# An attention stage rewritten from steps of two head pairs to slots of one pair

### Which function is being tuned?

```python
q = (x @ wq + bq).reshape(b, t, h, hd).transpose(0, 2, 1, 3)
k = (x @ wk + bk).reshape(b, t, h, hd).transpose(0, 2, 1, 3)
v = (x @ wv + bv).reshape(b, t, h, hd).transpose(0, 2, 1, 3)
scores = jnp.einsum('bhqd,bhkd->bhqk', q, k) * SCALE
probs = jax.nn.softmax(scores, axis=-1)
attn = jnp.einsum('bhqk,bhkd->bhqd', probs, v)
return attn.transpose(0, 2, 1, 3).reshape(b, t, d) @ wo + bo
```

### What does the change do?

A step of two pairs becomes two slots of one pair. In a slot TensorE issues the scores of one pair, the two maxima matmuls of one tile, at most one or two units of other work, and last the values of the slot two back, which are those of one pair (two heads) in place of four. The query and key projections come in pieces of 256 columns in place of 512, the values' input transposes and the other units get slots of their own, the shifts' layout in memory is turned so that the two heads of a pair come first, and some orders on GpSimd, VectorE and the DMA queue follow. `MLEAD`, the number of maxima tiles ahead of the first scores, goes from 40 to 44.

```diff
-QSTEPS = HALVES * AT
-MLEAD = MTILES + 8
-TAIL = 12
+QSLOTS = 2 * HALVES * AT
+OSLOTS = 2 * AT
+MLEAD = MTILES + 12
+VLAG = 2
+TAIL = 24
...
-        M2 = [sb(f"M2{n}", [P, 4, AT, HALVES]) for n in range(2)]
+        M2 = [sb(f"M2{n}", [P, 2, 2, AT, HALVES]) for n in range(2)]
...
-                if s < STEPS:
-                    if s >= PBUF // 2:
-                        a.wait_ge(pv_done, s - PBUF // 2 + 1)
-                    for pair in range(2):
-                        A.activation(PB[(s * 2 + pair) % PBUF][:, :], take("S", s, pair)[:, :],
-                                     ACT.Exp, scale=SCALE).then_inc(ring_read, 1)
+                if p < SLOTS_ALL:
+                    if p >= PBUF:
+                        a.wait_ge(pv_done, p - PBUF + 1)
+                    A.activation(PB[p % PBUF][:, :], take("S", p)[:, :], ACT.Exp, scale=SCALE
+                                 ).then_inc(ring_read, 1)
...
-                    _, b, g, n, m = name
+                    _, b, g, n, m, x = name
                     read("T", b, g, KD - 1)
                     bank = put(*name)
                     for k in range(KD):
-                        ins = T.matmul(bank[:, 0:GROUP], (WQ, WK)[n][:, k, m * P:(m + 1) * P],
-                                       HT[:, k, :], start=(k == 0), stop=(k == KD - 1))
+                        ins = T.matmul(bank[:, 0:256], (WQ, WK)[n][:, k, m * P:(m + 1) * P],
+                                       HT[:, k, x * 256:(x + 1) * 256], start=(k == 0), stop=(k == KD - 1))
...
-                for j in range(4):
+                for e in range(2):
+                    j = 2 * pair + e
                     head = quad * 4 + j
                     ins = T.matmul(PO[32 * j:32 * j + VW, :],
                                    VS[b % 2][:, kt, head * VW:(head + 1) * VW],
-                                   PB[(s * 2 + j // 2) % PBUF][:, j % 2 * GROUP:(j % 2 + 1) * GROUP],
-                                   start=(kt == 0),
-                                   stop=(kt == AT - 1))
+                                   PB[p % PBUF][:, e * GROUP:(e + 1) * GROUP],
+                                   start=(kt == 0), stop=(kt == AT - 1))
                 ins.then_inc(pv_done, 1)
...
-            for s in range(STEPS + TAIL):
-                if s < STEPS:
-                    for pair in range(2):
-                        scores(s, pair)
-                        w = MLEAD + 2 * s + pair
-                        if w < MTILES * BATCH * QUADS:
-                            maxima(w)
-                if 0 < s <= STEPS:
-                    with_values(s - 1)
-                for name in extra_units(s):
-                    unit(name)
+            for p in range(SLOTS_ALL + TAIL):
+                if p < SLOTS_ALL:
+                    scores(p)
+                at = p - VLAG
+                if p + MLEAD < MTILES * BATCH * QUADS:
+                    maxima(p + MLEAD)
+                for name in extra_units(p):
+                    unit(name)
+                if 0 <= at < SLOTS_ALL:
+                    with_values(at)
```

More of the change, by code:

```diff
@@ L1618, with extra_units @@
 SROW = 3 * AH_DIM
-QSTEPS = HALVES * AT
-BSTEPS = QUADS * QSTEPS
-STEPS = BATCH * BSTEPS
+QSLOTS = 2 * HALVES * AT
+BSLOTS = QUADS * QSLOTS
+SLOTS_ALL = BATCH * BSLOTS
+OSLOTS = 2 * AT
 MTILES = 2 * AT * HALVES
-MLEAD = MTILES + 8
-TAIL = 12
-def extra_units(s):
+MLEAD = MTILES + 12
+VLAG = 2
+TAIL = 24
+def extra_units(p):
     found = []
-    b, r = divmod(s, BSTEPS)
-    q, k = divmod(s + 4, QSTEPS)
+    b, r = divmod(p, BSLOTS)
+    q, k = divmod(p + 9, QSLOTS)
     if k == 0 and 0 < q < BATCH * QUADS:
         found += [("SH", q)]
-    if 9 <= s <= STEPS + 1 and s % AT == 1:
-        n = s // AT - 1
-        found += [("OT", n // HALVES, n % HALVES)]
+    n, k = divmod(p - VLAG - 1, OSLOTS)
+    if k == 0 and 0 < n <= BATCH * QUADS * HALVES:
+        found += [("OT", (n - 1) // HALVES, (n - 1) % HALVES)]
     if b + 1 < BATCH:
[L1639 to L1652, removed]
+        for g, at in ((0, r - 12), (1, r - 50)):
+            if at in (0, 2):
+                found += [("T", b + 1, g, at // 2)]
+            if 4 <= at < 20 and at % 2 == 0:
+                f = (at - 4) // 2
+                found += [("F", b + 1, g, f // 4, f // 2 % 2, f % 2)]
+            if 20 <= at < 28 and at % 2 == 0:
+                found += [("V", b + 1, g, (at - 20) // 2)]
+    if b < BATCH:
+        if r in (118, 120, 122, 124):
+            found += [("AT", b, (r - 118) // 2)]
+        if r in (121, 123, 125, 127):
+            found += [("Y", b, (r - 121) // 2)]
+    if b:
+        if r in (7, 11, 15, 19):
+            found += [("AT", b - 1, GT + (r - 7) // 4)]
+        if r in (9, 13, 17, 21):
+            found += [("Y", b - 1, GT + (r - 9) // 4)]
     return found
@@ L1733, in attention_stage @@
             ring += [("T", 0, g, k) for k in range(KD)]
-            ring += [("F", 0, g, n, k) for n in range(2) for k in range(KD)]
+            ring += [("F", 0, g, n, k, x) for n in range(2) for k in range(KD) for x in range(2)]
             ring += [("V", 0, g, c) for c in range(GT)]
@@ L1737, in attention_stage @@
         ring += [("SH", 0)]
-        for s in range(STEPS + TAIL):
-            if s < STEPS:
-                ring += [("S", s, pair) for pair in range(2)]
-                mring += [("M", w, e) for w in range(MLEAD + 2 * s, MLEAD + 2 * s + 2)
-                          for e in range(2) if w < MTILES * BATCH * QUADS]
-            for name in extra_units(s):
+        for p in range(SLOTS_ALL + TAIL):
+            if p < SLOTS_ALL:
+                ring += [("S", p)]
+            if p + MLEAD < MTILES * BATCH * QUADS:
+                mring += [("M", p + MLEAD, e) for e in range(2)]
+            for name in extra_units(p):
                 (mring if name[0] == "OT" else ring).append(name)
@@ L1770, in keep_qk @@
                 sp.wait_ge(lo_ready, (n_th + 1) * 2 * KD)
-                sp.wait_ge(ring_read, seat["F", b, g, 1, KD - 1] + 1)
+                sp.wait_ge(ring_read, seat["F", b, g, 1, KD - 1, 1] + 1)
                 cols = slice(g * GROUP, (g + 1) * GROUP)
@@ L1782, in fill_slice @@
                 if b:
-                    last = (b - 1) * BSTEPS + (quad + 1) * QSTEPS - 1
-                    sp.wait_ge(ring_read, seat["S", last, 1] + 1)
+                    last = (b - 1) * BSLOTS + (quad + 1) * QSLOTS - 1
+                    sp.wait_ge(ring_read, seat["S", last] + 1)
                 else:
@@ L1799, in place_shift @@
                 sp.wait_ge(ring_read, seat["SH", q] + 1)
-                sp.dma_start(shift_rows[q % 2].rearrange("c e t x -> (c e t) x"),
+                quad = q % QUADS
+                sp.dma_start(shift_rows[q % 2].rearrange("e c t x -> (e c t) x"),
                              SHF[q % 2][:, :].bitcast(F32)).then_inc(sh_out, 16)
                 sp.wait_ge(sh_out, 16 * (q + 1))
-                quad = q % QUADS
+                if q >= 1:
+                    sp.wait_ge(sh_in, 32 * q)
                 for e in range(2):
@@ L1806, in place_shift @@
                     sp.dma_start(QS[at:at + 1, 2 * quad:2 * quad + 2, :].bitcast(F32),
-                                 shift_rows[q % 2, :, e, :, :].rearrange("c t x -> c (t x)")
+                                 shift_rows[q % 2, e, :, :, :].rearrange("c t x -> c (t x)")
                                  .unsqueeze(0)).then_inc(sh_in, 16)
-                sp.wait_ge(sh_in, 32 * (q + 1))
             keep_qk(0, 0)
@@ L1832, in _ @@
                 sp.wait_ge(slice_in[quad], 16 * SLICE_DMAS * BATCH)
+            sp.wait_ge(sh_in, 32 * BATCH * QUADS)
         @block.gpsimd
@@ L1864, in low_parts @@
                     for k in range(KD):
-                        g_.wait_ge(ring_read, seat["F", b, g, n, k] + 1)
+                        g_.wait_ge(ring_read, seat["F", b, g, n, k, 1] + 1)
                         G.tensor_tensor(LO[n][:, k, :], F[n][:, k, :],
@@ L1896, in _ @@
                 value_bias(0, g)
-            for b in range(BATCH):
+            for b in range(BATCH + 1):
                 more = b + 1 < BATCH
@@ L1901, in _ @@
                 if b:
+                    output_bias(b - 1, 0)
+                    add_x(b - 1, 0)
+                if more:
+                    low_parts(b + 1, 0)
+                if b:
                     output_bias(b - 1, 1)
+                if more:
+                    value_bias(b + 1, 0)
+                    normed_x(b + 1, 1)
+                if b:
                     add_x(b - 1, 1)
                 if more:
-                    low_parts(b + 1, 0)
-                    value_bias(b + 1, 0)
-                    normed_x(b + 1, 1)
                     low_parts(b + 1, 1)
                     value_bias(b + 1, 1)
[L1910 to L1913, removed]
             g_.wait_ge(x_done, BATCH * HALVES)
@@ L1947, in maxima @@
                     v.wait_ge(m_full, u + 1)
```

(67 more changed lines are left out.)

### Where does the old version spend its time?

How to read it: one execution, slowest core, us unless ns; L and a number is a source line. 1 busy time by engine, 2 the same in 40 slices (tenths; PEclk the granted TensorE clock), 3 DMA queues, 4 the chain that set the end, 5 groups by cost and what they waited for, 6 DMA issues and landing times. The chain is left out here.

```text
span 3069.4 us, 37810 instructions
## 1 busy us (share of the span) xinstructions
PE 2481.5 (81%) x11576; PEld 1433.7 (47%) x11577; DVE 1491.4 (49%) x3179; ACT 1082.8 (35%) x1795; POOL 811.3 (26%) x1026
## 2 busy tenths in 40 slices
PE   8999999999688898048898889799997506999990
PEld 4666656666545777023333333333332503666650
DVE  4444444544531333728677578568781511222226
ACT  3333333333212121221666566566666101111112
POOL 2234323333352333140201310420202162222112
PEclk9999999999599999565999899899999557999995
DMA  8930000000220222325032031122100421111114
GB/s 214 174 4 0 0 0 0 0 0 0 74 76 34 85 87 88 111 86 70 29 70 42 28 70 26 23 75 39 22 1 1 167 84 61 45 45 46 45 45 165
DMA packets 136142, 171.30 MB, mean 56 GB/s; under 512 B 37976, under 2 KB 107960, under 8 KB 136056
## 3 DMA queue, kind: packets, MB, share of 16 engines
q1 hardware_dynamic: 123000, 134.48, 20.1%
q0 software_dynamic: 13056, 35.73, 3.3%
HBM read 92.24 MB, written 78.00 MB: 55 GB/s over the span
## 5 line engine op out<-in xcount | busy, mean ns | idle before, releaser
L1948 DVE TENSOR_REDUCE at_M<-at_MRING 128x1 f32<-128x512 f32 x1024 | 636.0, 682 | 282.7 <-PE at_MRING L2152 281.5
L2059 ACT ACTIVATE at_PB<-at_RING 128x1024 f32<-128x1024 f32 x512 | 495.7, 1022 | 155.8 <-PE at_RING L2165 152.5
L2152 PE MATMUL at_MRING<-at_KS,at_QS 48*128 48x512 f32 x1024 | 349.6, 458 | 81.7 <-DVE at_M L1948 59.0
L2181 PE MATMUL at_PO<-at_PB,at_VS 128*17 128x512 f32 x2048 | 275.6, 610 | 0.2
L2165 PE MATMUL at_RING<-at_QS,at_KS 49*128 49x512 f32 x1024 | 242.9, 471 | 25.5 <-ACT at_HI L2020 16.7
L2152 PEld LDWEIGHTS at_MRING<-at_KS,at_QS 48*128 48x128 f32 x1024 | 153.7, 198 | 214.3 <-DVE at_M L1948 179.8
L1319 ACT ACTIVATE ex_SG<-ex_PGA 128x176 f32<-128x176 f32 (+1 forms) x146 | 66.7, 457 | 527.7 <-PE ex_PGA L1369 527.7
L1342 DVE TENSOR_TENSOR ex_HH<-ex_SG,ex_PUP 128x176 f32<-128x176 f32 (+1 forms) x146 | 74.8, 512 | 364.7 <-PE ex_PUP L1369 364.7
L1369 PE MATMUL ex_PGA<-moe_WU,ex_XT 128*128 x584 | 203.3, 471 | 18.1 <-issue 10.5
L1409 PE MATMUL ex_PY<-moe_WD,ex_HT 128*128 (+1 forms) x864 | 211.2, 381 | 0.0
L2165 PEld LDWEIGHTS at_RING<-at_QS,at_KS 49*128 49x128 f32 x1024 | 98.6, 188 | 226.9 <-ACT at_PB L2059 115.7
(11 more groups left out here) (258 smaller groups left out, 3969.5 us busy)
## 6 DMA issues: line engine op xcount, KB each, us to landing
ex_XG<-routed_rows SPq DMA_DIRECT2D x160, 128.5 KB, 2.1
routed_rows<-mb_EMPTY SPq DMA_DIRECT2D x80, 256.0 KB, 8.7
cb_GY<-expert_rows SPq DMA_DIRECT2D x32, 512.0 KB, 5.0
at_QS<-qk_rows SPq DMA_DIRECT2D x96, 128.0 KB, 5.3
at_KS<-qk_rows SPq DMA_DIRECT2D x96, 128.0 KB, 8.5
qk_rows<-at_HI SPq DMA_DIRECT2D x16, 512.0 KB
qk_rows<-at_LO SPq DMA_DIRECT2D x16, 512.0 KB
moe_WU<-in_up SPq DMA_DIRECT2D x8, 1024.0 KB
```

Source lines behind the costliest of these rows:

```text
L1948: V.tensor_reduce(M2[q % 2][:, 2 * pair + e, qt, half:half + 1], MRING[u % NM][:, :], AX.X, ALU.max).then_inc(m_read, 1)
L2059: A.activation(PB[(s * 2 + pair) % PBUF][:, :], take("S", s, pair)[:, :], ACT.Exp, scale=SCALE).then_inc(ring_read, 1)
L2152: T.matmul(mput("M", w, e)[:, :], QS[rows, 2 * quad + pair, qt * P:(qt + 1) * P], KS[rows, 2 * quad + pair, half * GROUP:(half + 1) * GROU ...
L2181: ins = T.matmul(PO[32 * j:32 * j + VW, :], VS[b % 2][:, kt, head * VW:(head + 1) * VW], PB[(s * 2 + j // 2) % PBUF][:, j % 2 * GROUP:(j % ...
```

### How long did it take before?

| | |
|---|---|
| median of 3 runs | 3073.94 us (3073.39 to 3074.57) |
| the profiled execution's own time | 3071.34 us |
| its span | 3069.4 us |
| TensorE matmul (PE) busy in the span | 2481.5 us, 81% |
| VectorE (DVE) busy | 1491.4 us, 49% |
| ScalarE (ACT) busy | 1082.8 us, 35% |
| score matmuls of attention, first to last start | 1440.5 to 2354.5 us |
| maxima matmuls (L2152), x1024, busy | 349.6 us |
| score matmuls (L2165), x1024, busy | 242.9 us |
| value matmuls (L2181), x2048, busy | 275.6 us |
| exponentials on ScalarE (L2059), x512, busy | 495.7 us, mean 1022 ns |
| maxima on VectorE (L1948), x1024, busy | 636.0 us, mean 682 ns |

### Did it help?

Change in run time: +2.3%.

The changed kernel takes 3146.89 us (median of 4 runs, 3139.52 to 3147.62) against 3073.66 us before: a ratio (of the runs' means) of 1.0233, with a 95% interval of 1.0215 to 1.025. By the medians it is 73 us slower. The profiled execution spans 3144.5 us against 3069.4 us.

The account below looks back on a forecast made before the run. TensorE and VectorE were taken to share the limit. TensorE's 512 slots of 1.65 us make 845 us, 97 us above the 748 us of 256 steps; other effects about cancel, giving 3170 us, range 3105 to 3205 us.

Parts of the forecast that it names:

- The main cause: TensorE's value matmuls: a call of two heads still needs both passes, about 0.98 us, with half the array's columns empty.
- The slot: TensorE's slot without other units: 0.34, 0.33 and 0.98 us make 1.65 us; 512 slots take 845 us, 97 us above 748.
- VectorE stops being a limit: VectorE's four reductions would have 3.30 us where they had 2.92 us, so they would no longer limit.
- The step that was mis-sized: the other units: Spreading other units may save a few microseconds of buffer waits; eight additional projection pieces per token group may cost as much.
- The strongest way to the other side: Two heads' four value passes run in one round, about 0.54 us; time falls some 108 us to 2966 us; faster: 0.13.

### Why was the prediction right, and where its sum was off?

The prediction was 3170 us (3105 to 3205 us), slower; measured were 3146.89 us. The direction and the mechanism held, and two terms of the sum were too dear.

**The main cause.** The values of two heads, issued as one call, hold TensorE as long as those of four, and the change issues twice as many calls. A call of two heads takes 0.97 us in the kernel after, one of four 0.98 us before, and when one head of each pair was left out the call still took 0.96 us. With this part of the change alone, put into the kernel before, the kernel went from 3074.17 to 3162.21 us (+88 us). With it alone undone in the changed kernel, the time fell from 3146.89 to 3033.52 us (-113 us). That the empty columns are what is lost, and not something in each call, shows where the two heads were spread over all four column groups, 256 queries in each: the same number of calls took 0.56 us each and the kernel 2977.67 us.

This agrees with the Trainium skill, "TensorEngine Tiling (Array Packing)", section "Theoretical Speedup", by which a dimension of at most 32 allows a tiling factor of 4 and a speedup of up to 4 times: four heads of 17 columns each took 0.98 us, one took 0.96 us. The Trainium skill's page "TensorE: Matmul & The Clock Gate", Part 3, section "Measured speedup vs the span model", has each further tile add only about 4 ns, which makes 12 ns from one head to four, an estimate by that page; the trace, read to 0.01 us, shows about 20 ns, and it decides for this case.

**The slot.** The prediction added 0.34, 0.33 and 0.98 us to 1.65 us a slot, 845 us for 512 slots, 97 us above the 748 us of 256 plain steps of 2.92 us. Measured were 1.63 to 1.64 us a slot, so 835 to 840 us, or 87 to 92 us above. With the split alone put into the kernel before, a plain step (one without other units) took 3.27 us in place of 2.92 us and the kernel 88 us more, which bears this term out.

**VectorE stops being a limit.** This held. Over the whole loop, from 1430 us of the span on, TensorE waited 58.6 us for a free maxima bank in the kernel before, 4.0 us with the split alone and 1.9 us in the kernel after. The groups of the maxima matmuls from 1430 to 2450 us, in the kernel before and in the kernel after (count, then busy time and mean ns, then idle time before them and what ended most of it):

```profile
L2152 PE MATMUL at_MRING<-at_KS,at_QS 48*128 48x512 f32 x954 | 308.1, 433 | 62.2 <-DVE at_M L1948 58.6
```

```profile
L2163 PE MATMUL at_MRING<-at_KS,at_QS 48*128 48x512 f32 x959 | 205.3, 407 | 2.0 <-DVE at_M L1958 1.9
```

**The step that was mis-sized: the other units.** The prediction put the rest of the change at about nothing: a few microseconds saved by spreading the units, and as much spent on the smaller projection pieces. It is worth 41 us where values come four heads to a call (3074.17 to 3033.52 us), and 15 us where they come two to a call (3162.21 to 3146.89 us). The pieces do cost something: there are four more of them per token group (eight more matmuls; the prediction wrote eight pieces), and TensorE's query and key projections from 1430 us on were busy for 47.0 us before and 54.2 us after. What is saved is more. It is read from the waits; no run took the rest of the change apart.

With four heads to a call VectorE still limits, and the new order shortens several of TensorE's waits. Its wait for a maxima bank fell from 58.6 us to 42.2 us, as the same group of the kernel with the change but four heads to a call shows, from 1430 to 2430 us:

```profile
L2163 PE MATMUL at_MRING<-at_KS,at_QS 48*128 48x512 f32 x957 | 280.1, 433 | 42.9 <-DVE at_M L1958 42.2
```

This is where a unit between the two pairs' maxima gives VectorE time: a step that also holds a projection of the values took 4.05 us before and 3.44 us in the new order. The wait of the input transposes for GpSimd's normalised tokens fell from 10.7 us to nothing. The wait of the score matmuls for ScalarE's copies of the projections fell from 16.7 us to nothing, while their wait for ScalarE's exponentials rose from 2.9 to 16.3 us. How the 41 us divide among these is not shown. With two heads to a call there is hardly a wait for a maxima bank left to shorten.

What gives the 15 us is seen at two of the batches' boundaries. There, with the split alone, the transposes of the next batch's input wait for GpSimd's normalised tokens. TensorE's timeline of the kernel before with the split alone, the first matmul of such a wait:

```profile
1719.14 0.44 PE L2099 MATMUL at_RING<-at_IDENT,at_H 128*128 128x128 f32 x1 [5.61 <-POOL at_H L1855]
```

And TensorE's stretches of that kernel behind it: stretch, width, PE busy (count), granted clock, DMA share, GB/s:

```profile
1710.00:1720.00 10.00, 3.97 (x19) 0.78 0.00 1
1720.00:1730.00 10.00, 8.10 (x25) 0.54 0.00 0
```

The granted clock was at full speed, 2.4 GHz, from 1460 to 1710 us (1.00 in that stretch), and at half of it, 1.2 GHz, for part of both stretches here. The groups of TensorE from 1430 to about 2440 us put such waits at 15.5 us in all in that kernel (first line) and at nothing in the kernel after (second line), where the transposes come some slots later and GpSimd normalises those tokens ahead of the finished batch's output bias, which came first before:

```profile
L2099 PE MATMUL at_RING<-at_IDENT,at_H 128*128 128x128 f32 x48 | 9.8, 334 | 15.5 <-POOL at_H L1855 15.5
```

```profile
L2110 PE MATMUL at_RING<-at_IDENT,at_H 128*128 128x128 f32 x48 | 7.9, 286 | 0.0
```

In the kernel after the clock stays whole from 1460 us to the end of the loop; one stretch of TensorE, with the same columns:

```profile
1460.00:2420.00 960.00, 954.51 (x4555) 1.00 0.19 34
```

The sum is then: 97 us predicted, less 5 to 10 us for the slot, less 15 us for the rest of the change, which makes 72 to 77 us; measured were 73 us. In the two profiled executions the rest of the change is worth 20.0 us (3166.61 and 3146.62 us), of which the waits are 15.5 us. That the gain is these waits and the clock behind them is read from the traces; no run moved the transposes, or GpSimd's order, alone.

**The strongest way to the other side** was that four passes of two heads would run in one round of 0.54 us, with the kernel at 2966 us. Two heads in two column groups do not do that: 0.97 us. Two heads cut into halves over four groups come close, with 0.56 us, and their kernel, at 2977.67 us, came close to the time given for that case.

### What carries over to other kernels?

Where several small matmuls share the array by column groups, count the time by rounds, not by matmuls. Here a call lasted as long as its fullest group (0.96, 0.97 and 0.98 us for one, two and four heads), so cutting it into finer slots doubled its cost, until each piece was spread over all groups again (0.56 us). Before an order of work is made finer, ask which pieces run side by side only because they are issued together. And where one engine feeds a few banks that another empties, try other work between the fillings and not behind them: in this kernel a step with such a unit went from 4.05 to 3.44 us, though its work was the same.

### What did the runs show of the hardware beyond what was expected?

The same products took less time as more and smaller matmuls: eight of 256 columns over four groups held TensorE for 0.56 us, four of 512 columns over two groups for 0.97 us, though each head's weights were loaded twice as often.

TensorE's clock fell to half after small waits in a busy stretch. In the kernel before, around the first batch boundary (stretch, width, PE busy with count, granted clock, DMA share, GB/s), TensorE was busy for 7.72 of 10 us in the stretch in which the clock began to fall, and its longest wait there was 1.96 us, for a maxima bank:

```profile
1660.00:1670.00 10.00, 9.05 (x50) 1.00 0.26 50
1670.00:1680.00 10.00, 7.72 (x45) 0.87 0.76 109
1680.00:1690.00 10.00, 10.00 (x38) 0.50 0.01 2
```

The timeline's row for a call of four heads' values, which reads 1.05 us at full clock, then read this in the same kernel:

```profile
1678.60 1.91 PE L2181 MATMUL at_PO<-at_PB,at_VS 128*17 128x512 f32 x8
```
